# Turning and normalising both query halves of a head group in one slot of the maxima's ring

### Which function is being tuned?

```python
x = x + attn_a(_layernorm(x), ...)
x = x + ffn(_layernorm(x), router_w, w1, w2)      # 8 experts, top 2
q = jnp.einsum('bse,hde->bhsd', x, Wq) + bq[None, :, None, :]
...
scores = jnp.einsum('bhsd,bhtd->bhst', q, k) / jnp.sqrt(jnp.asarray(D, x.dtype))
w = jax.nn.softmax(scores, axis=-1)
o = jnp.einsum('bhst,bhtd->bhsd', w, v)
...
return o @ Wo.T + bo
...
x = x + ffn(_layernorm(x), router_w, w1, w2)
```

### Which lines change?

The two halves of a group are turned and normalised together, in one entry. `accS` grows from 512 to 1024 columns, and ACT copies the first half of a group into its left part, the second into its right. The entries in step kk = 12 are gone for groups 0 to 14; the entry in step kk = 3 (now ("out", G - 1)) has eight transposes that fill a whole slot, a reciprocal of 8 x 4 numbers and a product of 8 x 4 x 8. The last group keeps its halves, the first as ("half", 0) in kk = 12, the second in `attention_end`. ACT waits ahead of the first half's copy alone. Since the ring has 15 entries fewer, an odd number, the slots are counted the other way round (`1 - n % 2`), so that the last entries lie where they did.

```diff
-    if kk == 12:
-        return "out", 2 * G
+    if kk == 12 and G == GROUPS - 1:
+        return "half", 0
     if kk == 3 and G:
-        return "out", 2 * G - 1
+        return "out", G - 1
...
-        accS = SC[:, 2560:3072]
+        accS = SC[:, 2048:3072]
...
-        rc = sb("rc", [P, TPK, HG])
+        rc = sb("rc", [P, TPB, HG])
...
                 act.wait_ge(G_("pv_done"), 8 * (i + 1))
-                if i:
-                    act.wait_ge(G_("max_filled"), DR["out", i - 1] + 1)
-                act.activation(accS, acc[:], ACT.Copy).then_inc(G_("acc_stored"), 1)
+                if i % 2 == 0 and i:
+                    act.wait_ge(G_("max_filled"), DR["out", i // 2 - 1] + 1)
+                act.activation(accS[:, i % 2 * BLK:(i % 2 + 1) * BLK], acc[:], ACT.Copy).then_inc(G_("acc_stored"), 1)
...
-                return sm[:, DR[key] % 2, :]
+                return sm[:, 1 - DR[key] % 2, :]
...
-            def normalise(i, turned):
-
-                g, u = i // 2 % NG, i % 2
-                o4 = turned.rearrange("p (t j r) -> p t j r", t=TPK, r=RB)
-                link(dve.reciprocal(rc[:], o4[:, :, :, DH]))
-                dst = ob[:, TPK * u:TPK * (u + 1), HG * DH * g:HG * DH * (g + 1)]
+            def normalise(G, first, last, turned):
+
+                g, n = G % NG, last - first
+                o4 = turned.rearrange("p (t j r) -> p t j r", t=n, r=RB)
+                link(dve.reciprocal(rc[:, 0:n], o4[:, :, :, DH]))
+                dst = ob[:, first:last, HG * DH * g:HG * DH * (g + 1)]
...
                 if task[0] == "out":
-                    normalise(task[1], slot).then_inc(G_("max_taken"), 1)
+                    normalise(task[1], 0, TPB, whole).then_inc(G_("max_taken"), 1)
+                elif task[0] == "half":
+                    normalise(GROUPS - 1, 0, TPK, slot).then_inc(G_("max_taken"), 1)
...
-            def turn_output(slot):
-                for t in range(TPK):
-                    ins = pe.transpose(slot[:, t * P:(t + 1) * P], accS[:, t * P:(t + 1) * P], ident)
+            def turn_output(slot, first, last):
+                for t in range(first, last):
+                    ins = pe.transpose(slot[:, (t - first) * P:(t - first + 1) * P], accS[:, t * P:(t + 1) * P], ident)
...
                 if task[0] == "out":
-                    pe.wait_ge(G_("acc_stored"), task[1] + 1)
-                    turn_output(free_slot(*task)).then_inc(G_("max_filled"), 1)
+                    pe.wait_ge(G_("acc_stored"), 2 * task[1] + 2)
+                    turn_output(free_slot(*task), 0, TPB).then_inc(G_("max_filled"), 1)
+                elif task[0] == "half":
+                    pe.wait_ge(G_("acc_stored"), 8 * B - 1)
+                    turn_output(free_slot(*task), 0, TPK).then_inc(G_("max_filled"), 1)
```

### Where does the old version spend its time?

One profiled execution on the slowest core, in us unless ns is written; L12 is line 12 of the kernel. 1 busy time (PEld: TensorE's weight loads), 2 busy tenths in 40 slices (PEclk: granted clock), 3 DMA queues, 4 the chain that ended last, 5 costly groups with the idle time before them and its releaser, 6 DMA issues.

```text
span 1134.7 us, 23204 instructions
## 1 busy us (share of the span) xinstructions
PE 946.5 (83%) x8466; PEld 528.0 (47%) x8466; DVE 910.0 (80%) x1938; ACT 722.9 (64%) x1429; POOL 477.8 (42%) x703
## 2 busy tenths in 40 slices
PE   2852779577999999999999999999999999999660
PEld 1442779563333434344443443443344334599560
DVE  6488778449879999999988999988899996469352
ACT  3230344340479988888977889887788898645330
POOL 2026667665533655315610424640311111416675
PEclk9765899795569999999998999998899999899785
DMA  6442346465100121200121110131110001145452
GB/s 234 144 130 67 100 121 161 125 199 179 32 12 4 60 96 41 78 3 5 59 96 40 45 46 8 65 105 44 44 52 8 8 14 49 60 119 154 143 151 65
DMA packets 96497, 89.80 MB, mean 79 GB/s; under 512 B 17021, under 2 KB 79616, under 8 KB 96258
## 3 DMA queue, kind: packets, MB, share of 16 engines
q1 hardware_dynamic: 88194, 71.54, 20.0%
q0 software_dynamic: 8192, 16.79, 5.2%
HBM read 44.98 MB, written 43.25 MB: 78 GB/s over the span
## 4 chain that ended last, share of the span: by engine, by line
PE 49%; DVE 25%; issue 8%; POOL 8%; DMA 5%; ACT 3%; SPq 0%; DVEq 0%; POOLq 0%; ACTq 0%
PE acc L2155 18%; DVE mxp L1654 16%; PE six L2114 11%; PE misc L2114 5%; POOL hbs L655 4%; POOL xs L646 3%; DMA hbs<-yd,dest 2%; PE six L1947 2%; PE six L2127 2%; PE six L2076 2%; ACT PB L1170 2%; POOL SC L655 1%; PE acc L2139 1%; PE six L1883 1%; ACT SC L1157 1%
## 5 line engine op out<-in xcount | busy, mean ns | idle before, releaser
L1654 DVE TENSOR_REDUCE mxp<-six 128x2 f32<-128x1024 f32 x512 | 592.8, 1215 | 42.6 <-PE six L2127 39.6
L1170 ACT ACTIVATE PB<-six 128x512 f32<-128x512 f32 x688 | 388.2, 598 | 71.5 <-PE six L2114 39.5
L2155 PE MATMUL acc<-PB,Vg 128*32 128x256 f32 x3920 | 327.9, 407 | 13.9 <-ACT SC L1157 13.6
L2127 PE MATMUL six<-K,Q 32*128 32x512 f32 x1024 | 273.4, 532 | 12.3 <-DVE mxp L1654 11.2
L2114 PE MATMUL six<-Q,K 32*128 32x512 f32 x688 | 283.3, 518 | 0.0
L1170 ACT ACTIVATE PB<-misc 128x512 f32<-128x512 f32 x336 | 201.0, 598 | 57.8 <-PE misc L2114 35.7
L2114 PEld LDWEIGHTS six<-Q,K 32*128 32x128 f32 x688 | 113.1, 189 | 157.5 <-ACT PB L1170 93.6
L2114 PE MATMUL misc<-Q,K 32*128 32x512 f32 x336 | 173.8, 517 | 0.0
L646 POOL DMA_INDIRECT xs<-hbs,dest x128 | 127.4, 996 | 80.3 <-DVE dest L1497 44.2
L2155 PEld LDWEIGHTS acc<-PB,Vg 128*32 128x32 f32 x3920 | 79.5, 110 | 136.9 <-issue 81.9
L1067 ACT ACTIVATE PB<-PB 128x512 f32<-128x512 f32 x96 | 58.7, 613 | 122.0 <-DVE PB L1525 121.9
(11 more groups left out here) (325 smaller groups left out, 1000.0 us busy)
## 6 DMA issues: line engine op xcount, KB each, us to landing
yd<-PB SPq DMA_DIRECT2D x40, 256.0 KB
kq<-parts SPq DMA_DIRECT2D x16, 512.0 KB, 3.1
K<-kq SPq DMA_DIRECT2D x16, 512.0 KB, 3.8
Q<-kq SPq DMA_DIRECT2D x16, 512.0 KB, 4.6
xs<-turned SPq DMA_DIRECT2D x4, 1472.0 KB, 12.4
K<-xs SPq DMA_DIRECT2D x20, 256.0 KB, 4.2
Q<-xs SPq DMA_DIRECT2D x20, 256.0 KB, 4.5
kq<-parts SPq DMA_DIRECT2D x16, 256.0 KB, 3.4
```

The lines of the kernel that those rows point to most:

```text
L1170: act.activation(PB[:, s % 3, j, :], scores, ACT.Exp).then_inc(G_("act_taken"), 1)
L1654: dve.reduce_max(dst, taken_slot("max", s, i).rearrange("p (a n) -> p a n", a=2), AX.X).then_inc(G_("max_taken"), 1)
L2127: ins = pe.matmul(slot[:, c * BLK:(c + 1) * BLK], Q[rows, G % NG, t * P:(t + 1) * P], K[rows, G % NG, th * BLK:(th + 1) * BLK], start=True ...
L2155: ins = pe.matmul(acc[RB * j:RB * (j + 1), n], Vg[:, G % 2, t, j, :], PB[:, s % 3, j, n], start=(t == 0 and half == 0), stop=(t == TPB - 1 ...
```

### How long did it take before?

| | |
|---|---|
| median of 3 runs | 1135.01 us |
| lowest and highest | 1132.33 and 1137.3 us |
| span of the profiled execution | 1134.7 us |
| granted TensorE clock, mean | 0.887 |
| stretch at full clock in which the attention runs | about 329 to 942 us |

### Faster or slower?

Change in run time: -1.1%.

The changed kernel takes 1116.5 us, the median of 15 runs (1110.4 to 1123.1), against 1133.1 us, the median of 15 runs of the kernel before (1119.3 to 1137.3). The ratio is 0.9887, with a 95% interval from 0.9865 to 0.9910. Three later comparisons with the same kernel gave 0.9894, 0.9872 and 0.9907. In the means of the later comparisons the few slow executions, over 1.5% above the fastest of their kernel, are left out. The forecast of 1127.0 us had the direction right. The time lies 10.5 us lower, outside its range of 1122.5 to 1131.5 us.

What follows compares the result with a forecast made beforehand. The prediction took DVE as the bound, with PE and ACT 4% faster. It summed 11.6 - 3.1 - 0.5 = 8.0 us saved, off a median of 1135.0, to 1127.0 us, range 1122.5 to 1131.5 us.

Steps and rivals of the forecast that it cites:

- Removed in kk = 12: 15 entries gone from DVE in kk = 12, twelve at 0.80 us and three at 0.68: 11.6 us saved.
- Added in kk = 3: DVE's entry in kk = 3, twice as wide, costs 0.22 us more in fourteen groups: 3.1 us, bounds 2.1 and 3.5.
- Moved elsewhere: ACT's copies, POOL's shift work, SP's small transfers and the old batch's transposes: all free.
- The last group: Four more transposes on PE in the last group, with no slack there: the whole 0.5 us on the path.
- The sum: 11.6 - 3.1 - 0.5 = 8.0 us saved, bounds 6.2 and 9.5; chance 0.60.
- The clock: Rival: a shift swaps the clock states of groups 7 and 11, 1.9 us more or less; chance 0.16.
- The reference: The saving was taken off the median of three runs of the kernel before, 1135.0 us, uncertain by some 2 us.
- the pause was PE's and ACT's time: Rival: new waits behind kk = 12 give back half of the 11.6 us, 1132.8 us; chance 0.18.
- TensorE's order sets the pace: Rival: kk = 12 gives nothing, eight transposes in kk = 3 stand bare, 15 x 0.5 = 7.5 us, 1142.5 us; chance 0.06.

Runs made afterwards that it cites:

- e6: The kernel before, with four more transposes in kk = 3 of groups 7 and 11, their results unused: 1126.9 us, ratio 0.9955.
- e8: The changed kernel, with the first pass put ahead of the values' product in kk = 3 of groups 1 to 14: 1129.3 us, ratio 1.0006.
- e3: The changed kernel plus a reciprocal and a product on DVE in kk = 12 of groups 0 to 14, without slot or transposes: 1122.7 us, ratio 0.9936.
- e7: The changed kernel with only four transposes in kk = 3 of groups 7 and 11, DVE's wide work kept: 1120.4 us, ratio 0.9933.
- e2: The changed kernel with all eight transposes in kk = 3, but DVE normalising the second half alone: 1115.1 us, ratio 0.9882.
- e12: The changed kernel itself, run again on another chip: 1115.5 us, ratio 0.9907.

### Why was the prediction wrong?

**Removed in kk = 12: right.** 11.8 us against 11.6. The round trip of 0.80 us went with the entry, and no wait took its place. In the attention DVE's waits for the first pass fell from 70 to 51. Twelve of the 70 stood in the entries of kk = 12:

```profile
DVE mxp L1654 <- PE six L2127: 28.8, 70, 1.8
```

```profile
DVE mxp L1654 <- PE six L2130: 20.7, 51, 1.8
...
DVE rs L1188 <- POOL ve L858: 1.2, 2, 0.6
```

The first fence is of the kernel before, the second of the changed one (total, times, longest). Two readings on the way were a little off: from start to start a step is 2.26 to 2.27 us and not 2.28, and ahead of the entries of groups 1, 5 and 9 there was a wait of 0.19 to 0.20 us.

**Added in kk = 3: the term of 3.1 us was too large.** It was about 1.7: 1.65 in twelve groups, and 0.03 and 0.05 in groups 7 and 11 when e6 is the measure. The durations were well estimated (348 ns for a reciprocal taken as 335, 424 ns for a product taken as 424, 1.07 us for transposes taken as 1.15). What failed in this term was to add 0.22 us to the 0.68 us that the narrow entry took, as if these were DVE's own. DVE's own were 0.49 to 0.50: in group 15 of the kernel before, where no slot is needed next, another instruction starts at 944.50, 0.50 us behind the reciprocal of 944.00:

```profile
944.29 0.29 DVE L1676 TENSOR_TENSOR SC<-six,rc 128x128 f32<-128x128 f32 x1
944.50 1.63 DVE L1366 BATCH_NORM_STATS2 st<-x 128x6 f32<-128x128 f32 x8
```

So 0.72 of the wide entry are DVE's own (e8), and the other 0.07 PE's eight transposes. In groups 2, 6 and 10 it is 0.88 us, of which PE's part is 0.16.

**Moved elsewhere: "all this is free" was wrong for POOL.** With kk = 12 gone DVE comes 0.7 us earlier to a result of POOL in kk = 15 of groups 5 and 9, and waits 0.6 us for it both times (the last row above). This gives back 1.4 us; with e3's stand-in in kk = 12 the wait was gone again (-0.7 us in both steps). That POOL had waited for DVE 237.8 us in all said nothing of this one result. The last group cost 0.4 us where 0.5 were forecast.

**The sum.** -11.8 + 1.7 - 0.6 + 1.4 + 0.4 = -8.9 us, against the 8.0 of the forecast. The sum of the direct terms held within 0.9 us, in part by luck: 1.4 us too much for kk = 3 and 0.6 us in kk = 2 that nobody forecast stand against 1.4 us of waits for POOL.

**The clock: this step failed.** Its case was "a shift by some microseconds can bring group 7 into the state of group 11 or the other way round", either way by 1.9 us. It saw the place and the pause, but treated the fall as something that the change could only shift. The change itself puts 0.43 us of work into a pause of 0.75. Both groups are at the upper level in the changed kernel's profile, and the right comparison was not group 7 with group 11 but both with the 12.2 us that the piece takes there. Against the earlier trace rows that is 1.2 + 3.1 = 4.3 us to kk = 7. The runs put it at 4 to 5 us in the mean (e6, e7).

**The reference.** In the four comparisons the means of the changed kernel lie 13.9, 12.0, 14.4 and 11.2 us below those of before, 12.9 on average. 8.9 of it are direct, and some 4 are the clock's. The distance of 10.5 us between 1127.0 and 1116.5 is then 0.9 for the direct terms, some 4 for the clock, and 1.9 for the three runs that the forecast was taken off, since 1135.0 was above the 1133.1 of 15 runs. The rest, some 4 us, lies in the two samples: the median of before is 2.0 us above its mean (1131.1), that of the changed kernel 0.7 below its own (1117.2), and their means differ by 1.0 us more than the average. In the later comparisons the kernel before had medians of 1128.3 to 1130.3; how much of that is the chips' is open.

**The rivals.** Nothing of PE's or ACT's was late behind kk = 12, so *the pause was PE's and ACT's time* fell. *TensorE's order sets the pace* was right about one place: the wide entry's last 0.07 us are PE's (e2), but its 0.5 us of transposes never stood bare. e8 shows how near that is.

### What carries over to other kernels?

When an entry of a ring disappears, take what lies between the consumer's instructions on both sides, not its own duration; when an entry grows, first subtract the producer's round trip (here 0.14 + 0.50 + 0.05 us), since growth below that floor costs nothing, and ask how much later the producer's own work makes the next filling. Look at what the moved work does to pauses of TensorE that end in a fall of its clock: 0.43 us more of transposes there were worth 4 to 5 us over two places. And take the reference from more than three runs when the change is as small as their spread.

### What was not expected of the hardware?

- Eight transposes in place of four, in a pause of PE, kept the upper level of the clock: 0 of 18 places fell against 6 of 8, and the time at the lower level is 219 us in e6 against 234. The Trainium skill ("TensorE: Matmul & The Clock Gate", "Part 4: PE-mode transpose") says that a transpose does not count as busy time of PE in the same way for the clock. The runs here differ: in this place four more transposes kept the clock up.
- The clock rises in group 0 at times from 303.9 us (e12) to 329.4 us (before), with the instructions ahead of it unchanged. Between the first profile of the changed kernel (326.0) and e12's, group 0 alone differs by 8.9 us, steps of 3.5 us against 2.3. These two executions as a whole differ by only 1.3 us, so how much of the spread between runs comes from it is not shown. What decides it is open.
- A reciprocal out of PSUM takes 247 and 348 ns for 16 and 32 numbers of a partition, 6.3 ns a number. The one of 8 numbers that the forecast used beside them, at 203 ns, reads SBUF.
- The order of products on PE decides whether two that use 32 rows each run together. Moving one by one place cost 0.67 to 0.79 us in each kk = 3 (e8).
